# Attention and a gated step: two pairs of PSUM banks for the scores, one pair for everything auxiliary

## What was changed

The scores of even steps go to banks 0 and 1, those of odd steps to banks 4 and 5. The scores of step g wait for the exponential of step g-2 in place of g-1. All auxiliary units use banks 6 and 7, and each waits until the unit just before it has been read. The sums over the values stay in banks 2 and 3, and every engine's list of instructions keeps its order.

```diff
-        SC, PV = 0, 2
+        PV, AUX = 2, 6
...
+        def score_banks(g):
+            return 4 * (g % 2)
+
         def aux(unit):
-            return 4 + 2 * (number[unit] % 2)
+            return AUX
...
-                nc.scalar.activation(probs[:, g % 2, :].rearrange("p (b c) -> p b c", c=CH), ps[:, SC:SC + 2, :],
+                nc.scalar.activation(probs[:, g % 2, :].rearrange("p (b c) -> p b c", c=CH), ps[:, score_banks(g):score_banks(g) + 2, :],
                                      ACT.Exp, scale=SCALE).then_inc(probs_ready, 1)
...
-            def twin(lhs, rhs, start, stop):
+            def twin(to, lhs, rhs, start, stop):
 
                 for e in range(2):
-                    ins = nc.tensor.matmul(ps[:, SC + e, :], lhs[half[e], :], rhs[half[e], :], start=start, stop=stop)
+                    ins = nc.tensor.matmul(ps[:, to + e, :], lhs[half[e], :], rhs[half[e], :], start=start, stop=stop)
...
-                if g > 0:
-
-                    pe.wait_ge(probs_ready, g)
-                twin(kq[:, KH, keys], kq[:, QH, cols], True, False)
...
+                if g > 1:
+
+                    pe.wait_ge(probs_ready, g - 1)
+                to = score_banks(g)
+                twin(to, kq[:, KH, keys], kq[:, QH, cols], True, False)
...
             def wait_banks(u):
-                if u > 1:
-
-                    mixed_order = "zT" in (plan.units[u - 1][0], plan.units[u - 2][0])
-                    pe.wait_ge(aux_free, 2 * u if mixed_order else 2 * u - 2)
+                if u > 0:
+                    pe.wait_ge(aux_free, 2 * u)
```

More of the change, by code:

```diff
@@ L697, in scores @@
                     pe.wait_ge(aux_free, full(("keys_queries", p, 3)))
-                if g > 0:
-                    pe.wait_ge(probs_ready, g)
-                twin(kq[:, KH, keys], kq[:, QH, cols], True, False)
-                twin(kq[:, KL, keys], kq[:, QH, cols], False, False)
-                twin(kq[:, KH, keys], kq[:, QL, cols], False, False)
+                if g > 1:
+                    pe.wait_ge(probs_ready, g - 1)
+                to = score_banks(g)
+                twin(to, kq[:, KH, keys], kq[:, QH, cols], True, False)
+                twin(to, kq[:, KL, keys], kq[:, QH, cols], False, False)
+                twin(to, kq[:, KH, keys], kq[:, QL, cols], False, False)
                 if n % T == 0:
                     pe.wait_ge(max_in, 32 * (g // T + 1))
-                twin(ones, max_rows[g // T % 2], False, True)
+                twin(to, ones, max_rows[g // T % 2], False, True)
             def pv_half(g, swap):
```

## What the kernel has to compute

```python
x = L0_attn_x                                   # 1 x 2048 x 128, fp32
x = x + layernorm(attention(layernorm(x)))      # 16 heads of 64
x = x + layernorm(gated_step(layernorm(x)))
# attention: qkv = x @ W_w.T + W_b
#   dots = q k^T / 8; attn = softmax(dots); out = (attn v) @ out_w.T + out_b
# gated_step, with c0 = in_c for each row:
#   f, i = sigmoid(...), sigmoid(...); g = tanh(...); c = f*c0 + i*g
#   h = tanh(x @ wo.T + c @ uo.T + bo)
```

## Baseline

| | |
|---|---|
| median of 3 runs | 1522.33 us (1521.87 to 1522.74) |
| profiled execution | 1523.26 us, span 1521.3 us |
| PE (TensorE matmul) busy | 1469.7 us, 97% |
| DVE (VectorE) busy | 1387.4 us, 91% |
| ACT (ScalarE) busy | 1146.7 us, 75% |
| chain that ended last | PE 94%, DVE 3% |
| score matmuls (L688): busy; idle before them | 480.4 us; 4.9 us, ended by the exponential (L404) |
| max products (L757): busy; idle before them | 224.1 us; 9.0 us |
| subtraction for the low part (L544), VectorE | 646.8 us, x512, 1264 ns each |
| maximum of a max product (L523), VectorE | 603.1 us, x496, 1217 ns each |

### Profiler output for the unedited kernel

One profiled execution on the slowest core, in us unless ns is written; L12 is line 12 of the kernel. 1 busy time (PEld: TensorE's weight loads), 2 busy tenths in 40 slices (PEclk: granted clock), 3 DMA queues, 4 the chain that ended last, 5 costly groups with the idle time before them and its releaser, 6 DMA issues.

```text
span 1521.3 us, 31112 instructions
## 1 busy us (share of the span) xinstructions
PE 1469.7 (97%) x12673; PEld 1271.4 (84%) x12673; DVE 1387.4 (91%) x1483; ACT 1146.7 (75%) x1161; POOL 185.2 (12%) x139
## 2 busy tenths in 40 slices
PE   5799999999999999999999999999999999999985
PEld 3488898888889899888988899888888889888753
DVE  7799999999999999999999999999999999999765
ACT  1487877878788777878777787887788787787861
POOL 3100110001100111001100011001110011000333
PEclk8799999999999999999999999999999999999997
DMA  1002222022222211222220222221112222222110
GB/s 40 8 1 9 8 16 8 4 8 9 15 9 11 7 11 7 9 10 9 16 8 4 8 9 15 9 11 6 13 6 9 10 9 9 18 48 8 7 6 28
DMA packets 19550, 17.26 MB, mean 11 GB/s; under 512 B 10128, under 2 KB 15760, under 8 KB 19408
## 3 DMA queue, kind: packets, MB, share of 16 engines
q1 hardware_dynamic: 19408, 15.28, 19.3%
HBM read 5.71 MB, written 1.05 MB: 4 GB/s over the span
## 4 chain that ended last, share of the span: by engine, by line
PE 94%; DVE 3%; issue 1%; ACT 1%; DMA 0%; POOL 0%; SPq 0%; POOLq 0%; DVEq 0%; ACTq 0%
PE ps L715 46%; PE ps L688 31%; PE ps L757 7%; PE ps L836 6%; PE ps L902 1%; DVE chunk_max L633 1%; PE ps L787 1%; DVE chunk_max L523 1%; PE ps L794 0%; DVE stats L479 0%; ACT probs L404 0%; PE ps L675 0%; PE ps L925 0%; PE ps L922 0%; DMA x_first<-in_x_dram 0%
## 5 line engine op out<-in xcount | busy, mean ns | idle before, releaser
L544 DVE TENSOR_TENSOR probs_lo<-probs,probs_hi 128x1024 fp32r<-128x1024 f32 x512 | 646.8, 1264 | 71.3 <-ACT probs_hi L411 61.3
L404 ACT ACTIVATE probs<-ps 128x1024 f32<-128x1024 f32 x512 | 525.8, 1027 | 244.3 <-PE ps L688 239.8
L523 DVE TENSOR_REDUCE chunk_max<-ps 128x2 f32<-128x1024 f32 x496 | 603.1, 1217 | 3.1 <-PE ps L757 2.9
L411 ACT CAST probs_hi<-probs 128x1024 fp32r<-128x1024 f32 x512 | 537.7, 1050 | 16.3
L688 PE MATMUL ps<-staged 64*128 64x512 f32 x3072 | 480.4, 404 | 4.9 <-ACT probs L404 4.9
L715 PE MATMUL ps<-probs_hi,values_hi 64*128 64x512 f32 x2040 | 457.8, 405 | 0.5 <-ACT numer L457 0.4
L715 PE MATMUL ps<-probs_hi,values_lo 64*65 64x512 f32 x2040 | 444.0, 390 | 0.0
L715 PE MATMUL ps<-probs_lo,values_hi 64*128 64x512 f32 x2040 | 443.7, 390 | 0.0
L688 PEld LDWEIGHTS ps<-staged 64*128 64x128 f32 x3072 | 322.8, 186 | 49.7 <-ACT probs L404 14.7
L715 PEld LDWEIGHTS ps<-probs_lo,values_hi 64*128 64x128 f32 x2040 | 233.7, 185 | 57.0 <-issue 0.2
L715 PEld LDWEIGHTS ps<-probs_hi,values_hi 64*128 64x128 f32 x2040 | 232.7, 185 | 23.5 <-issue 5.2
(11 more groups left out here) (86 smaller groups left out, 482.7 us busy)
## 6 DMA issues: line engine op xcount, KB each, us to landing
recip<-recip SPq DMA_DIRECT2D x31, 256.0 KB, 11.1
wp<-in_w_pair_dram SPq DMA_DIRECT2D x8, 257.0 KB, 2.7
x_first<-in_x_dram SPq DMA_DIRECT2D x4, 256.0 KB, 4.3
max_rows<-minus_max SPq DMA_DIRECT2D x64, 2.0 KB
out_dram<-xn SPq DMA_DIRECT2D x4, 256.0 KB, 2.3
ffn<-in_w_ffn_dram SPq DMA_DIRECT2D x1, 832.0 KB, 13.8
wo<-in_w_out_dram SPq DMA_DIRECT2D x8, 64.0 KB, 1.8
sums<-numer SPq DMA_DIRECT2D x31, 4.0 KB, 2.0
```

The costliest lines, as they stand in the source:

```text
L404: nc.scalar.activation(probs[:, g % 2, :].rearrange("p (b c) -> p b c", c=CH), ps[:, SC:SC + 2, :], ACT.Exp, scale=SCALE).then_inc(probs_r ...
L411: nc.scalar.copy(probs_hi[:, g % 4, :], probs[:, g % 2, :]).then_inc(hi_ready, 1)
L523: nc.vector.tensor_reduce(chunk_max[:, k % 2, :, t, c], ps[:, a:a + 2, :], AX.X, ALU.max).then_inc(aux_free, 2)
L544: nc.vector.tensor_tensor(probs_lo[:, g % 4, :], probs[:, g % 2, :], probs_hi[:, g % 4, :].bitcast(F32), ALU.subtract).then_inc(lo_ready, 1)
```

## Measured

Run time went up by 23.2%.

The changed kernel took 1873.42 us (median of 4 runs, 1864.14 to 1889.35) against 1522.1 us before: a ratio of 1.2318, 95% interval 1.2231 to 1.2406. That is 351 us more. It was forecast slower, but at 1745 us with a range up to 1785 us; the time lies above the range.

A forecast was written before the change was run, and what follows sets the result against it. The prediction took TensorE, busy 97% of the span, to set the time: 1522 us plus waits of 10, 146, 41, 6 and 28 us, less 5 us, made 1748 us. It forecast 1745 us, range 1695 to 1785 us.

The forecast's parts named there:

- The second pair of score banks brings 5 us.: Score matmuls on TensorE: a second bank pair removes their 4.9 us wait for the exponential, the whole gain.
- A unit behind a max product waits 2.0 us, 146 us in all.: 28 key-query, 14 value and 31 output units on TensorE each wait 2.0 us for VectorE's read: 146 us.
- The product behind a key-query unit waits 1.45 us for its read, behind a value unit 0.4 us, behind a turn 0.2 us, and an ordinary step loses 0.03 us: about 63 us.: Max product waits: 41 us behind key-query units, 6 us behind value units, 0.2 us per turn; ordinary steps lose 10 us.
- A turn waits 0.7 us, 22 us in all.: Each of 31 turns, seven pairs behind a max product, waits 0.7 us; 28 us with the next product's 0.2 us.
- TensorE's clock: No term in the forecast: every pair of matmuls on TensorE was taken at about 0.228 us.
- VectorE reads the units as soon as they are written and the waits vanish: Auxiliary units: VectorE no longer behind, only the 4.9 us gain left, 1517 us; chance of faster 0.02.
- The sum without a clock: The forecast's terms for the whole kernel: 10 + 146 + 41 + 6 + 28 - 5 us on top of 1522 us.

## Review

### Why the direction was right and the time 128 us too low

The main cause of the measured outcome is the single auxiliary pair of banks, in the places where a projection, value or output unit or a turn shares it with the max products: TensorE must wait until VectorE has read the product just written. With the scores put back in one pair and the auxiliary pair left single the kernel took 1867.4 us, as the changed kernel's 1873.4 us; with the scores in one pair and the other units given a pair of their own it took 1553.4 us. In the loop, from the first value matmul to the last max product, the loss has two parts: 263 us of later starts, and 76 to 83 us from TensorE's clock at half for 165 us more than before.

- *The second pair of score banks brings 5 us.* It brought nothing that shows. The wait of 4.9 us went to 0.0, but it lay ahead of the loop, and there TensorE now waits 4.9 us for the read of a max product; the loop starts 8.4 us later.
- *A unit behind a max product waits 2.0 us, 146 us in all.* Right. The distance from the max product to the unit grew from 0.23 to 2.35 us, 148 us over 70 units.
- *The product behind a key-query unit waits 1.45 us for its read, behind a value unit 0.4 us, behind a turn 0.2 us, and an ordinary step loses 0.03 us: about 63 us.* A bit small: 79 us. The idle times were 1.35 us (37.8 us over 28) and 0.56 us (7.8 over 14), and the start is later than these by up to the tail of the last matmul pair. The ordinary step was right: with no unit in it and at full clock it took 2.555 us on average against 2.535 us, 0.02 us more.
- *A turn waits 0.7 us, 22 us in all.* Too small: 36 us over 30 turns, 1.2 us each.
- *TensorE's clock.* This is the step that failed. The sum took every pair of matmuls at 0.228 us, as in a loop that never stood still (granted clock 1.00 in the middle of the trace before), and had no term for what the engine does after a stall. The page before gave a hint of it: its first slices and its last one, where TensorE waits, have a clock of 0.7 or 0.8. In the changed kernel the mean clock was 0.939 in the profiled run and pairs came 0.42 us apart after a stall of 2.2 us. When the stalls of the kernel with the scores in one pair were filled with matmuls that nobody reads, the half clock vanished from the loop and 1867.4 us became 1805.5 us, with the waits as long as before. So the clock cost 62 us there, and by the distances 76 to 83 us in the changed kernel.
- *VectorE reads the units as soon as they are written and the waits vanish* (the way to the other side, 1517 us). It didn't happen: in a round with a key-query unit VectorE spent 1.21 us on its subtraction ahead of a 1.22 us maximum, while TensorE stood.

The sum without a clock was 226 us and the later starts measured 263 us; some 10 us lie outside the loop, which the sum left as it was; the clock, with 76 to 83 us, was the larger part of the 128 us missed. The sizes of the waits failed too: with no half clock in the loop the kernel with the scores in one pair still took 1805.5 us, 20 us above the range. The time also became less even, and with the clock: the four runs took 1864, 1870, 1877 and 1889 us at mean clocks of 0.946, 0.944, 0.939 and 0.931, where the kernel before had 1521.8 to 1522.7 us.

### What to carry to other kernels

Before a buffer is taken from one use and given to another, find for each use how long after a write the next write comes, and how long the reader takes, its earlier work in line counted in: here 0.23 us against some 2.3 us, in only 70 places of the loop. Where waits are put on the engine that sets the time, count them in full, from start to start, and, if it is TensorE and they are as long as the 1.8 to 2.25 us here, look for stretches of half clock behind them and add these. If banks must be shared, put those units together that stand far apart in the order: the same eight banks, with the scores in one pair and units and maxima apart, cost 2%, not 23%.

### What was not expected of the hardware

- A stop of about 2 us was often enough for the granted clock to go from 1.00 to 0.50 afterwards, with TensorE already busy again; it then stayed there for over 3 us (in the trace of the changed kernel from 870 to 874 us). This began 48 times in the loop of the changed kernel, 43 times within 2 us after one of the 70 stops of 1.8 to 2.25 us. The Trainium skill, "TensorE: Matmul & The Clock Gate" (HAM oscillation), describes falls repeated once for each wait in a kernel whose waits are on transfers; here the waits were on VectorE, and only part of them brought a fall.
- More matmuls made a kernel faster: 1,696 that nobody reads, 219.3 us of busy time, took 62 us off the kernel with the scores in one pair.
- With the first half of each unit moved behind the first half of the values, no stop in the loop was longer than 1.63 us, half clock fell to 22.3 us of the loop's 1553 us, and the kernel took 1736.7 us. Four of its 45 stops of 1.3 us or more were still followed by a fall. Why some stalls bring a fall and others don't was not tried.
